# New places for steps, an opening with one batch, and a routing step moved in a two-layer transformer kernel

## What was changed

The first load is split in two halves of a batch, and `load_x(1)` goes behind the parameters and the rotary tables. VectorE normalises batch 0 alone, and then takes the statistics of batch 1; batch 1 is normalised and transposed behind the values of batch 0 (`second_batch`). Some small copies of constants move with it. Attention 0 gets a new place `{bb}s`, behind the first scores. Eight places of `STEPS[0, 0]` change, and the sum stays 32 for the attention. In `STEPS[0, 1]` the place `start` has 3 steps in place of 1, `sum0` and `sum2` 1 in place of 2. `weights1(0)` moves from round 3 of the choice of tokens to behind the branches of the same attention.

```diff
--- before.py
+++ after.py
@@ -90,13 +90,13 @@
...
     (0, 0): {
-        "0qk0": 1, "0qk1": 1, "0b0": 2, "0a1": 2, "0b1": 1, "0b2": 1, "0a3": 1, "0b3": 1, "0a4": 1, "0b4": 1, "0a5": 1, "0b5": 1,
-        "0b6": 1, "0a7": 2, "0b7": 1, "1qk1": 2, "1a0": 1, "1b0": 1, "1a1": 2, "1b2": 1, "1b3": 1, "1a5": 1, "1b5": 1, "1b6": 1,
+        "0qk0": 1, "0qk1": 1, "0s": 1, "0b0": 1, "0a1": 1, "0b1": 1, "0a2": 1, "0b2": 1, "0a3": 1, "0b3": 1, "0a4": 1, "0b4": 1, "0a5": 1, "0b5": 1,
+        "0b6": 1, "0a7": 2, "0b7": 1, "1qk1": 1, "1v": 1, "1s": 1, "1a0": 1, "1b0": 1, "1a1": 1, "1b2": 1, "1b3": 1, "1a5": 1, "1b5": 1, "1b6": 1,
         "1a7": 1, "1b7": 2, "routing0": 1, "routing1": 2, "routing2": 1, "routing4": 1, "routing5": 1, "routing6": 3, "routing7": 4,
...
     (0, 1): {
-        "start": 1, "sum0": 2, "sum1": 1, "sum2": 2, "sum3": 1, "ln0": 1, "ln1": 2, "round1": 1, "round4": 1, "round7": 1, "gates1": 1, "0exp": 1, "1exp": 1,
+        "start": 3, "sum0": 1, "sum1": 1, "sum2": 1, "sum3": 1, "ln0": 1, "ln1": 2, "round1": 1, "round4": 1, "round7": 1, "gates1": 1, "0exp": 1, "1exp": 1,
         "0max": 1, "0pv": 1, "1max": 1, "1pT": 2, "1pv": 2, "sel": 2, "sel_max": 3, "routing0": 1, "routing1": 1, "routing2": 1,
@@ -407,6 +407,7 @@
...
         big_loaded = per_layer("big_loaded")
+        x_first_loaded = sem("x_first_loaded")
         consts_made, folds_ready, folds_done = sem("consts_made"), per_layer("folds_ready"), per_layer("folds_done")
@@ -531,12 +532,14 @@
...
-            load_x(0)
+            first = TILES_PER_BATCH // 2
+            sp.dma_start(X[:, 0:first, :], x_v[:, 0:first, :]).then_inc(x_first_loaded, 16)
+            sp.dma_start(X[:, first:2 * first, :], x_v[:, first:2 * first, :]).then_inc(x_loaded[0], 16)
             rotary = C_AT["cos"][0]
             sp.dma_start(con_sb[:, 0:rotary], consts[:, 0:rotary]).then_inc(con_loaded, 16)
-            load_x(1)
             sp.dma_start(par_sb[:, 0:P0_N], params[:, 0:P0_N]).then_inc(par0_loaded, 16)
             sp.dma_start(con_sb[:, rotary:], consts[:, rotary:]).then_inc(rotary_loaded, 16)
+            load_x(1)
             load_x(2)
@@ -599,7 +602,7 @@
...
                         tiles(f"{bb}qk{hf}")
-                    tiles(f"{bb}v")
+                    tiles(f"{bb}v", f"{bb}s")
                     for t in range(TILES_PER_BATCH):
@@ -879,7 +882,7 @@
...
                     mm.then_inc(lnT_ready[of], 1)
-                if q == GT // 4 - 1:
+                if q == GT // 4 - 1 and (of, n) != (0, 0):
                     pe.wait_ge(lnT_done[of], 4 * (n + 1))
@@ -935,6 +938,8 @@
...
                 pe.wait_ge(pT_done_dve, n + 1)
+                if n == 0:
+                    pe.wait_ge(lnT_done[0], 4)
                 if t >= 2:
@@ -942,12 +947,14 @@
...
-            def attention0(b, bb, tiles, before_last=nothing):
+            def attention0(b, bb, tiles, before_last=nothing, behind_values=nothing):
                 alone = tiles is nothing
...
                 for hf in range(HALF):
+                    if b == 0:
+                        pe.wait_ge(lnT_done[0], hf + 1)
                     for m in range(4):
@@ -961,7 +968,9 @@
...
                 tiles(f"{bb}v")
+                behind_values()
                 scores(b, 0, alone)
+                tiles(f"{bb}s")
                 for t in range(TILES_PER_BATCH):
@@ -1038,11 +1047,17 @@
...
+            def second_batch():
+
+                pe.wait_ge(rope_mul, 8)
+                transposed(0, 0, 4, range(2, 4), banks=4)
+
             def layer0_attention(g, tiles):
                 if g == 0:
-                    transposed(0, 0, 0, banks=4)
+                    transposed(0, 0, 4, range(2), banks=4)
                 for bb in range(GB):
-                    attention0(g * GB + bb, bb, tiles, next_group if (g, bb) == (0, GB - 1) else nothing)
+                    attention0(g * GB + bb, bb, tiles, next_group if (g, bb) == (0, GB - 1) else nothing,
+                               second_batch if (g, bb) == (0, 0) else nothing)
@@ -1294,13 +1309,15 @@
...
-            def attention0(b, bb, tiles, between_tiles):
+            def attention0(b, bb, tiles, between_tiles, behind_values=nothing):
                 alone = tiles is nothing
...
                 tiles(f"{bb}v")
+                behind_values()
+                tiles(f"{bb}s")
                 softmax_exp(b, 0, alone)
@@ -1347,15 +1364,19 @@
...
+                def second_batch():
+                    normed_tiles(0, GT // 2, GT)
+                    transposed(0, 0, 4, range(2, 4), banks=4)
+
                 if g == 0:
                     normed_tiles(0, 0, GT // 2)
-                    normed_tiles(0, GT // 2, GT)
+                    transposed(0, 0, 4, range(2), banks=4)
                 else:
...
                     copy(bvo1[:], bank(0, 0, 3 * DIM)).then_inc(folds_done[1], 1)
-                transposed(0, g, 0, banks=4)
-                attention0(g * GB, 0, tiles, nothing)
+                    transposed(0, g, 0, banks=4)
+                attention0(g * GB, 0, tiles, nothing, second_batch if g == 0 else nothing)
                 attention0(g * GB + 1, 1, tiles, between_tiles)
@@ -1790,6 +1813,14 @@
...
+            def second_batch():
+
+                normed_tiles(0, TILES_PER_BATCH, GT)
+                vec.tensor_copy(before_b[:], con("before")).then_inc(consts_made, 1)
+                vec.tensor_copy(ones_b[:], ones).then_inc(consts_made, 1)
+                vec.tensor_copy(row_b[:], con("row_no")).then_inc(consts_made, 1)
+                vec.tensor_copy(tile_b[:], con("tile_no")).then_inc(consts_made, 1)
+
             def layer0_attention(g, tiles):
@@ -1804,6 +1835,8 @@
...
                         if t == 3:
+                            dve.wait_ge(par1_loaded, 16)
+                            vec.tensor_scalar(bq_scaled[:], par("bq"), SCALE1, None, ALU.mult).then_inc(consts_made, 1)
                             for b in range(GB, BATCH):
@@ -1915,7 +1948,6 @@
...
                         tables(1, 0, 4)
-                        weights1(0)
                     elif r == (ROUNDS - 3, ROUNDS - 1)[g]:
@@ -2032,21 +2064,20 @@
...
                 branches(g, tiles)
-
-            half = GT // 2
-            for b in range(GB):
-                dve.wait_ge(x_loaded[b], 16)
-                statistics(0, tiles_of(0), b * half, (b + 1) * half)
-                variance(0, b * half, (b + 1) * half)
-            for b in range(GB):
-                normed_tiles(0, b * half, (b + 1) * half)
+                if g == 1:
+                    weights1(0)
+
+            half, quarter = GT // 2, GT // 4
+            dve.wait_ge(x_first_loaded, 16)
+            statistics(0, tiles_of(0), 0, quarter)
+            dve.wait_ge(x_loaded[0], 16)
+            statistics(0, tiles_of(0), quarter, half)
+            variance(0, 0, half)
+            normed_tiles(0, 0, half)
+            dve.wait_ge(x_loaded[1], 16)
+            statistics(0, tiles_of(0), half, GT)
+            variance(0, half, GT)
             dve.wait_ge(con_loaded, 16)
-            vec.tensor_copy(before_b[:], con("before")).then_inc(consts_made, 1)
-            vec.tensor_copy(ones_b[:], ones).then_inc(consts_made, 1)
-            vec.tensor_copy(row_b[:], con("row_no")).then_inc(consts_made, 1)
-            vec.tensor_copy(tile_b[:], con("tile_no")).then_inc(consts_made, 1)
-            dve.wait_ge(par1_loaded, 16)
-            vec.tensor_scalar(bq_scaled[:], par("bq"), SCALE1, None, ALU.mult).then_inc(consts_made, 1)
             dve.wait_ge(rotary_loaded, 16)
```

## The program it belongs to

```python
x = L0_attn_x                                        # (4, 1024, 128)
x = x + _L0_attn_ref(_layernorm(x), wq, wk, wv, wo)  # rotary, softmax over 1024 keys, per batch
x = x + _L0_ffn_ref(_layernorm(x), gate_w, Wg, Wu, Wd, Sg, Su, Sd)   # top 2 of 8 experts of width 352, and a shared one
x = x + _L1_attn_ref(_layernorm(x), ...)             # three branches: compressed blocks, 64 chosen tokens, windows of 32; gates
x = x + _L1_ffn_ref(_layernorm(x), gate_w, w1, w2, w3)

def _L1_ffn_ref(...):
    logits = x @ gate_w.T
    routing_weights, selected = phi_routing(logits)  # the weights of the two experts of each token
    ...
    for e in range(E):
        h = jax.nn.silu(x @ w1[e].T) * (x @ w3[e].T)
        out = out + wte[:, e:e + 1] * (h @ w2[e].T)
```

## Baseline

| | |
|---|---|
| time, median of 3 runs (lowest to highest) | 909.92 us (909.07 to 912.84) |
| time of the profiled execution, span in it | 907.29 us, 905.5 us |
| busy TensorE / VectorE / ScalarE / GpSimd | 768.2 / 505.0 / 337.9 / 401.3 us |
| TensorE's mean granted clock, as a share of full speed | 0.955 |
| TensorE busy in 0 to 20 us | 8.24 us |
| TensorE busy in 380 to 400 us, granted clock | 13.50 us, 0.83 |
| TensorE busy in 560 to 580 us, granted clock | 4.14 us, 0.52 |
| TensorE busy in 600 to 620 us, granted clock | 15.42 us, 0.80 |
| TensorE's waits before score matmuls (L917) for ScalarE's value copies | 4.8 us in 4 waits |
| TensorE's waits before transposes of probabilities (L930) for ScalarE's exponentials | 7.6 us in 5 waits |

### One profiled run, no edit

How to read it: one execution, slowest core, us unless ns; L and a number is a source line. 1 busy time by engine, 2 the same in 40 slices (tenths; PEclk the granted TensorE clock), 3 DMA queues, 4 the chain that set the end, 5 groups by cost and what they waited for, 6 DMA issues and landing times. The chain is left out here.

```text
span 905.5 us, 17566 instructions
## 1 busy us (share of the span) xinstructions
PE 768.2 (85%) x5662; PEld 675.6 (75%) x5663; DVE 505.0 (56%) x1552; ACT 337.9 (37%) x757; POOL 401.3 (44%) x407
## 2 busy tenths in 40 slices
PE   4999978899899799868998865488998899899990
PEld 2575746687779689767798864468898899899990
DVE  4556856855555455253565656697457563744443
ACT  2333522452344433233565433344544433112221
POOL 2103130015334556357355782434358466566652
PEclk9999999999999999988999998598999999999995
DMA  8000010202214556663134544303356676887754
GB/s 308 1 1 1 1 47 3 63 12 83 77 58 117 150 157 169 198 179 96 45 118 135 152 122 123 124 13 111 108 168 190 179 224 195 285 267 231 234 155 145
DMA packets 89820, 114.21 MB, mean 126 GB/s; under 512 B 10896, under 2 KB 64016, under 8 KB 89360
## 3 DMA queue, kind: packets, MB, share of 16 engines
q1 hardware_dynamic: 79760, 92.77, 33.0%
q0 software_dynamic: 9984, 20.47, 8.2%
HBM read 96.68 MB, written 16.52 MB: 125 GB/s over the span
## 5 line engine op out<-in xcount | busy, mean ns | idle before, releaser
L823 PE MATMUL PS<-tile_xT,weights_mem 128*128 128x128 f32 x2184 | 290.5, 279 | 18.0 <-ACT tile_xT L1245 11.0
L823 PEld LDWEIGHTS PS<-tile_xT,weights_mem 128*128 128x128 f32 x2184 | 270.9, 194 | 27.2 <-issue 18.3
L679 POOL DMA_INDIRECT home<-tile_y,home_at x156 | 155.9, 999 | 223.8 <-ACT tile_y L1245 176.2
L661 POOL DMA_INDIRECT tile_x<-rows,token_at x156 | 153.1, 981 | 122.5 <-DVE home_at L1674 59.1
L815 PE MATMUL PS<-expert_mem,hidT 128*128 x1092 | 151.6, 279 | 3.2 <-issue 1.1
L1497 DVE TENSOR_TENSOR hidT<-act_g,PS 128x512 f32<-128x512 f32 (+1 forms) x140 | 87.1, 622 | 104.7 <-PE PS L823 84.2
L815 PEld LDWEIGHTS PS<-expert_mem,hidT 128*128 128x128 f32 x1092 | 135.6, 193 | 7.0 <-issue 5.7
L1256 ACT ACTIVATE act_g<-PS 128x512 f32<-128x512 f32 (+1 forms) x140 | 76.8, 549 | 169.9 <-PE PS L823 168.8
L1245 ACT ACTIVATE tile_y<-PS 128x128 f32<-128x128 f32 x117 | 32.5, 278 | 108.0 <-PE PS L815 107.0
L1245 ACT ACTIVATE attention_mem<-PS 128x512 f32<-128x512 f32 (+4 forms) x62 | 37.1, 608 | 86.8 <-PE PS L930 48.5
L941 PEld LDWEIGHTS PS<-attention_mem 128*128 128x128 f32 x512 | 61.8, 196 | 7.3 <-issue 5.4
(11 more groups left out here) (267 smaller groups left out, 1042.2 us busy)
## 6 DMA issues: line engine op xcount, KB each, us to landing
weights_mem<-in_wg SPq DMA_DIRECT2D x78, 256.0 KB
weights_mem<-in_wu SPq DMA_DIRECT2D x78, 256.0 KB
weights_mem<-in_wg SPq DMA_DIRECT2D x78, 176.0 KB
weights_mem<-in_wu SPq DMA_DIRECT2D x78, 176.0 KB
rows<-routed SPq DMA_DIRECT2D x4, 1024.0 KB, 5.8
normedT<-home SPq DMA_DIRECT2D x16, 256.0 KB, 4.2
routed<-home SPq DMA_DIRECT2D x16, 256.0 KB, 5.0
tile_x<-rows,token_at POOLq DMA_INDIRECT x156
```

The costliest lines, as they stand in the source:

```text
L661: pool.indirect_dma_start(tile_x[:, t % X_BUFS, :], None, rows[l][g], bass.IndirectOffsetOnAxis(ap=token_at[:, n % 2, t:t + 1], axis=0)).t ...
L679: pool.indirect_dma_start(home[l][g], bass.IndirectOffsetOnAxis(ap=home_at[:, n % 2, t:t + 1], axis=0), tile_y[:, t % Y_BUFS, :], None).th ...
L823: mm = nc.tensor.matmul(bank(tile_banks(alone, c % 2)[m], j * P, (j + 1) * P), weights_mem[:, c % W_BUFS, m, j * P:(j + 1) * P], tile_xT[: ...
```

## Forecast, written ahead of the run

TensorE, busy 85% of the span, was taken to bound the kernel; gains of 3 + 1 + 3 + 2 = 9 us where it stands still gave a forecast of 901.5 us, range 896.5 to 907.5.

## Timing with the edit

Change in run time: -1.0%.

| | before | after |
|---|---|---|
| median (lowest to highest), 4 executions each | 909.5 us (907.49 to 912.84) | 899.65 us (898.41 to 903.88) |
| ratio of the times, 95% interval | | 0.9896 (0.9851 to 0.9942) |
| profiled execution, span in it | 907.29 us, 905.5 us | 903.88 us, 902.0 us |

The change takes 1.04% off the time, some 9.5 us (0.0104 x 909.5). So the traces are read by stretches here, and the medians say what the whole is worth. Executions more than 1.5% above the fastest of their kernel are left out of all medians and ratios; there are two of them, both with the three tiles alone (918.23 and 918.28 us).

What follows compares the result with a forecast made beforehand.

Steps and rivals of the forecast that it cites:

- the opening: Kernel start, one batch first: first query product near 12.5 us, scores near 25.5 instead of 28.54; 3 us gained.
- the new places in the third and fourth batch: One step per batch between first scores and transposed probabilities, where TensorE waits for maximum and exponential; about 1 us gained.
- the tiles ahead of the sums: First group's sums: three steps ahead fill TensorE's 3.83 us standstill; about 3 us gained.
- the routing weights: Weights moved out of the chain before TensorE's 3.67 us wait to behind the branches; 2 us net, with some clock regained.
- the vector engine's other statistics: Opening: first batch's scales, at 10.21 us, only had to wait behind the second batch's statistics.
- 2.7 us that the scores wait anyway: Opening: the second batch's eight transposes, about 2 us, would lie partly under this wait before the scores.
- the sums start some 2 us later, which costs part of it: First group's sums: three steps ahead delay the sums by some 2 us, costing part of the filled gap.
- the slow products: First group's sums: six products after the gap take 1.62 us, those before 0.91; that excess may go too.
- forecast as 1.8: Behind the branches the 2.7 us of weights precede another tile's product with under 1 us slack; some 1.8 us come back.

## Afterwards

### Why the total was right, and which of its terms were not

Forecast were 901.5 us; measured were 899.65 us. The direction, the range and the place of the effect (TensorE standing still) were right. The four terms of the sum, forecast as 3 us for the opening, 1 us for the new places in the third and fourth batch, 3 us for the tiles ahead of the sums and 2 us for the routing weights, were not: one was far too small and the others too large or unproven. Their errors cancelled, so the close total is luck.

**Main cause: the new places in the third and fourth batch.** They make most of the gain. Put into the old kernel alone, they give a ratio of 0.9908 (0.9869 to 0.9947), or 8.4 us. The whole change has 0.9896, and without them 0.9976 is left, so there they are worth 0.9896 / 0.9976 = 0.992, or 7.3 us (3 to 12 us, an estimate from the two intervals). What they do is small: a step that stood elsewhere now stands behind the first scores of a batch, where TensorE waited 2.55 us in each batch for the row maximum and the exponential. The old kernel, third batch, then fourth (L917 are the scores, L930 the transposes of the probabilities):

```profile
129.99 3.22 PE L917 MATMUL PS<-attention_mem 128*128 128x512 f32 x4 [2.46 <-ACT attention_mem L1245]
135.76 1.09 PE L930 MATMUL PS<-con_sb,attention_mem 128*128 128x128 f32 x8 [2.55 <-ACT attention_mem L1294]
136.69 1.88 PE L917 MATMUL PS<-attention_mem 128*128 128x512 f32 x4
...
229.71 1.97 PE L930 MATMUL PS<-con_sb,attention_mem 128*128 128x128 f32 x8 [2.55 <-ACT attention_mem L1294]
231.47 2.62 PE L917 MATMUL PS<-attention_mem 128*128 128x512 f32 x4
```

Slow scores (3.22 and 2.62 us where 1.88 is the time at full clock) stand before the second wait in the third batch and behind it in the fourth.

**The step that failed: "about 1 us" for these places.** It was taken from the waits of the whole kernel as the page sums them (4.8 and 7.6 us), with a guess of what part would go. Two things were missed. They show when the changed kernel is laid beside the same kernel with these places alone put back, in two stretches: from the values of the third batch to the tables, and on to the next router's products. First, the waits: TensorE's idle time in the two stretches was lower by 2.2 and 1.9 us. It was not only those for the exponential; for instance, a wait of 1.8 us for the routing's picks is gone from the third batch. Second, the clock. With the places put back, TensorE waited 2.56 us in each batch, and behind each of these waits the granted clock was about 0.6 of full for over 4 us (the next scores took 3.32 and 3.24 us in place of 1.88), that is, mostly at 1.2 GHz. In the changed kernel TensorE's busy time for the same matmuls was lower by 1.8 and 2.05 us. So in these two traces about half of the gain is time that no list of waits shows. The clock's part is not fixed: with the places alone in the old kernel the first stretch took 53.2 us against 55.1, as a slow stretch stayed in it at another point, and the second took 119.9 against 123.7 us.

The Trainium skill, on the page "TensorE: Matmul & The Clock Gate", section "HAM oscillation — how this bites in real kernels", reckons the cost of slow clock as half of the time spent at 1.2 GHz. The trace agrees with that: the stretches of 4.4 and 4.3 us with a mean clock of 0.61 and 0.60 hold about 3.4 us at 1.2 GHz each (an estimate from these means), which would cost about 1.7 us each, and the busy time was lower by 1.8 and 2.05 us.

**The opening, forecast 3 us.** It gave 1.7 us alone (ratio 0.9981, 0.9953 to 1.0009), and the scores start 1.3 us earlier. TensorE's first product did come earlier, but two readings of the forecast failed. First, the scales of the first batch came no earlier (10.68 us against 10.21). Their statistics were ready at 6.1 us, but GpSimd needs a constant from a transfer that landed only at 8.6 us: issued at 1.78 us, it took 6.8 us, where it had been issued at 1.24 us and taken 5.0. The forecast had taken the vector engine's other statistics for the only thing in the way. So the first query product came at 13.92 us and not at 12.5. Second, it counted on 2.7 us that the scores wait anyway. In the old kernel that is the time from the start of the values (25.81 us) to the scores (28.54 us); TensorE stood idle for only 0.78 us of it, so the second batch's transposes found little to hide under. Then the second batch's transposes and the wait for them took back 1.6 us of a lead that was 2.9 us at the values.

**Three tiles ahead of the sums, forecast 3 us.** Alone they gave 0.6 us (ratio 0.9993, 0.9966 to 1.0019), with 3 us at the edge of what the times allow; taken out of the changed kernel they made no difference that the times show (0.9875 against 0.9896, overlapping intervals). The gap of 3.8 us did go. But the work ahead of the first normed transposes stayed at six tile steps, and these transposes wait for the sums on VectorE and GpSimd: TensorE runs out of steps and waits 6.6 to 6.8 us there, where it had waited 1.4. The old kernel:

```profile
405.97 1.15 PE L880 MATMUL PS<-con_sb,normed 128*128 128x128 f32 x8 [1.37 <-DVE normed L1540]
```

The forecast's "the sums start some 2 us later, which costs part of it" was the right thought with too small a price. Nor did the slow products simply go with the gap: in the changed kernel the first tile's six products take 1.62 us again, and behind the longer wait the transposes took 1.97 us in place of 1.15 (two kernels without the tiles show 1.97 us there too, behind waits of 1.4 and 1.7 us).

The tiles may even cost time. From the first normed transposes to the scores of the choice, the four kernels without them (the old one, the new places alone, the opening alone, all but the tiles) took 21.7 us each, with a clock of 0.84 or 0.85: one slow stretch. With the tiles alone it was 21.8 us, at 0.85. But the whole change took 25.1 us (398.51 to 423.58), and so did it without the moved weights, and 25.0 us without the new places, all three at 0.70 or 0.71: two slow stretches. These are single traces, and the medians with and without the tiles (899.65 and 899.5 us) do not tell a loss from noise, so whether the tiles give or cost stays open.

**The routing weights, forecast 2 us.** The trace shows both sides that were forecast. The 2.7 us of work leave the chain to the limit, and the branches start 2.0 us sooner than with the weights put back. Behind the branches a wait of 1.6 us appears, forecast as 1.8. That makes 0.4 us net where 2 were written. The mis-sized part is the wait for the limit: it fell only from 3.6 to 2.2 us (3.7 in the old kernel), half of the 2.7 us of work. The rest went into one small VectorE copy of the same chain, which took 1.43 us in place of 0.14. Moved forward, it falls into an add on GpSimd (L738) and ends 0.08 us behind it. The changed kernel, and then the old one:

```profile
607.74 2.36 POOL L738 TENSOR_TENSOR attention_mem<-attention_mem,bvo 80x1024 f32<-80x1024 f32 x1
608.75 1.43 DVE L1901 COPY attention_mem<-attention_mem 4x64 f32<-4x64 f32 x1
...
611.30 2.36 POOL L735 TENSOR_TENSOR attention_mem<-attention_mem,bvo 80x1024 f32<-80x1024 f32 x1
615.24 0.14 DVE L1868 COPY attention_mem<-attention_mem 4x64 f32<-4x64 f32 x1
```

The two further kernels with the weights moved show the same (1.22 and 1.23 us, ending 0.07 and 0.08 us behind the add); in the five kernels with the weights in their old place the copy comes behind the add and takes 0.14 us. No run changed the add or the copy alone, so that the add holds the copy up is read from the order of times and not tested.

By the times nothing is settled: put back, the ratio is 0.9907 (0.9871 to 0.9942) against 0.9896, and the three other parts alone multiply to 0.9908 x 0.9981 x 0.9993 = 0.9882, which leaves nothing for the weights. Whether the move gains anything stays open.

### What to carry to other kernels

Where two streams of work share an in-order engine, look for the one place per round where that engine waits for a chain of others (scores, maximum, exponential) and put a ready step exactly there, even if the number of steps stays the same; count the slow products behind the wait as well as the wait. Filling a gap need not help when a later point waits for a chain that the filling does not shorten: here the wait only moved. Taking work out of a chain need not shorten it by that work either: what follows may slide into another engine's work. The Trainium skill, in "Perfetto Trace Analysis", section "Optimization Strategy", advises to follow each gap to what releases it and to make that come sooner. The sums fit this: their gap of 3.8 us was filled, but what the transposes behind it wait for did not come sooner, and no gain was measured (ratio 0.9993).

Add up the terms by separate runs before believing a sum that came out right.

### What was not expected of the hardware

The same wait in front of the same matmuls was followed by a low clock in one kernel and not in the other. With only the new places put into the old kernel, the scores behind a wait of 2.46 us ran slowly, with a granted clock of 0.79 over 8.2 us:

```profile
129.80 3.60 PE L917 MATMUL PS<-attention_mem 128*128 128x512 f32 x4 [2.46 <-ACT attention_mem L1246]
...
129.80:138.00 8.20, 7.46 (x38) 5.05 (x39) 1.23 (x1) 2.18 (x4) 0.00 (x0) 0.79 0.45 130
```

In the whole change the corresponding wait was 2.45 us, the same scores took 1.95 us, and the clock was 1.00 over its 8.2 us:

```profile
128.60:136.80 8.20, 7.42 (x53) 6.20 (x54) 1.87 (x4) 2.18 (x4) 0.00 (x0) 1.00 0.46 130
```

The values ahead of the wait took 2.05 us in both. Two executions also differ elsewhere in where the clock is low, and the spread of one kernel goes with it: with the places alone, eight executions took 896.37 to 906.58 us, and the fastest of them had a mean clock of 0.956, the slowest 0.943. What decides whether the clock falls behind such a wait, no run here shows. So a difference of 3 us between two single traces of this kernel says nothing until the stretch is found that makes it.
